# A fused attention and expert layer on one core: the first part reordered, pads and weights moved to SyncE's queue, expert rows fetched at other points of GpSimd's program

## The diff under test

In the first part each engine's program is put in another order: VectorE does the statistics of block f+2, then the router and the places of block f, then the norms and the shared expert; the normalising itself goes from VectorE to ScalarE (`Identity` with scale and bias); the router's ranking has one operation less (L623 to L629, 0.42 us each). The rows of zeros are written by SyncE with a register as address, in place of GpSimd's indirect transfers. The ten loads of attention weights are issued at every second tile. Semaphores are cleared in ranges. In the attention part, the two fetches of steps 2 and 3 become one ahead of the masks and one between the q and k additions, spread over steps 1 to 3; the weighting goes to step 3 and the adding ahead of the masks of step 0.

```diff
-                sp.wait_ge(s["raw_zero"], 1)
-                sp.dma_start(wraw[0:QL, :, 0:QR], group("L0_attn_w_dq_rope", QR)).then_inc(s["aw_in"], 16)
-                sp.dma_start(wraw[QL:P, :, QR:RC], group("L0_attn_w_dv", HG * VH)).then_inc(s["aw_in"], 16)
-                sp.dma_start(nraw[0:QL, 0], a["L0_attn_w_dq_nope"]).then_inc(s["aw_in"], 16)
-                sp.dma_start(nraw[QL:P, 1], a["L0_attn_w_dk_nope"]).then_inc(s["aw_in"], 16)
+                sp.wait_ge(s["pad_ready"], 1)
+                for e in range(NE):
+                    row = sp.value_load(pad_at[0:1, e:e + 1], min_val=0, max_val=NE * REG * P - P)
+                    sp.dma_start(xs_d[bass.ds(row, P), :], zero[:, :]).then_inc(s["pad_out"], 16)
...
+                weights = [(wraw[0:QL, :, 0:QR], group("L0_attn_w_dq_rope", QR)),
...
-                sp.wait_ge(s["xs_out"], 16 * (2 * NBLK * BT + NE))
+                    weights.append((wkraw[:, g, 0:QR].rearrange("p (h c) -> p h c", c=ROPE), wink[:, g * HG:(g + 1) * HG, NOPE:D]))
+
+                sp.wait_ge(s["xs_out"], 16 * (2 * NBLK * BT))
+                sp.wait_ge(s["pad_out"], 16 * NE)
...
                         sp.dma_start(ys_v[j], ty[:, j % RING, :]).then_inc(ty_out[j % RING], 16)
+                        if j == 0:
+                            sp.wait_ge(s["raw_zero"], 1)
+                        if j % 2 == 0 and j // 2 < len(weights):
+                            dst, of = weights[j // 2]
+                            sp.dma_start(dst, of).then_inc(s["aw_in"], 16)
...
                 rounding(0)
                 for f in range(NBLK):
-                    rounding(f + 1)
                     pool.wait_ge(s["slot_ready"], f + 1)
                     for t in range(BT):
                         for j in range(2):
                             nc.gpsimd.indirect_dma_start(xs_d[:, :], bass.IndirectOffsetOnAxis(ap=slot[:, j, tok(f, t):tok(f, t) + 1], axis=0),
                                                          xn_all[:, tok(f, t), :], None).then_inc(s["xs_out"], 16)
+                    rounding(f + 1)
                 pool.wait_ge(s["w_lo"], E1)
-                pool.wait_ge(s["pad_ready"], 1)
-                pool.wait_ge(s["zero_set"], 1)
-                for e in range(NE):
-                    nc.gpsimd.indirect_dma_start(xs_d[:, :], bass.IndirectOffsetOnAxis(ap=pad_at[:, e:e + 1], axis=0),
-                                                 zero[:, :], None).then_inc(s["xs_out"], 16)
                 nc.gpsimd.memset(raw, 0.0).then_inc(s["raw_zero"], 1)
...
+                def norm_apply(f):
+                    act.wait_ge(s["off_ready"], f + 1)
+                    for t in range(BT):
+                        nc.scalar.activation(xn_all[:, tok(f, t), :], xb[:, f % XB, t, :], ACT.Identity, bias=mean_off[:, f % 2, t:t + 1],
+                                             scale=rstd[:, f % 2, t:t + 1]).then_inc(s["xn_ready"], 1)
...
                 norm_rstd(0)
+                norm_apply(0)
+                norm_rstd(1)
                 split_x(0)
-                norm_rstd(1)
+                norm_apply(1)
                 rounded(0)
                 for f in range(NBLK):
-                    small(f)
                     if f:
                         nc.scalar.preload_act_table_set("natural_log_exp_and_others")
-                    small_exps(f)
+                    router_exp(f)
+                    squares(f, 0)
+                    if f + 1 < NBLK:
+                        split_x(f + 1)
+                    squares(f, 1)
+                    rms_exps(f)
                     if f + 2 < NBLK:
                         norm_rstd(f + 2)
-                    if f + 1 < NBLK:
-                        split_x(f + 1)
                     silus(f, 0)
                     split_n(f)
+                    if f + 2 < NBLK:
+                        norm_apply(f + 2)
                     silus(f, 1)
                     rounded(f + 1)
...
-                def norm_apply(f):
+                def norm_off(f):
                     dve.wait_ge(s["ln_rstd"], f + 1)
-                    for t in range(BT):
-                        nc.vector.tensor_scalar(xn_all[:, tok(f, t), :], xb[:, f % XB, t, :], mv[:, f % 2, t, 0:1], rstd[:, f % 2, t:t + 1],
-                                                ALU.subtract, ALU.mult).then_inc(s["xn_ready"], 1)
+                    nc.vector.scalar_tensor_tensor(mean_off[:, f % 2, :], mv[:, f % 2, :, 0], -1.0, rstd[:, f % 2, :], ALU.mult, ALU.mult).then_inc(s["off_ready"], 1)
...
-                def small_parts(f):
...
+                def router_logits(f):
...
+                    nc.vector.tensor_reduce(rmx[:, :], pa[:, :, A_ROUT:A_N], X, ALU.max).then_inc(s["rmax"], 1)
+                    dve.wait_ge(s["rmax"], f + 1)
+                    nc.vector.tensor_tensor(rd[:, :, :], pa[:, :, A_ROUT:A_N], rmx[:, :].unsqueeze(2).to_broadcast([P, BT, NE]),
+                                            ALU.subtract).then_inc(s["rdiff"], 1)
+
+                def rope_keys(f, q):
+                    if q == 0:
+                        dve.wait_ge(s["misc_ready"], f * SPB + 1)
+                    t = slice(q * NT, (q + 1) * NT)
+                    src = pa[:, t, A_KR:A_KR + ROPE]
+                    nc.vector.tensor_tensor(kcos[:, t, :], src, cst("cos").rearrange("p (t c) -> p t c", c=ROPE), ALU.mult).then_inc(s["kr_part"], 1)
+                    nc.vector.tensor_tensor(ksin[:, t, :].rearrange("p t (a c) -> p t a c", a=2),
+                                            src.rearrange("p t (a c) -> p t a c", a=2)[:, :, ::-1, :],
+                                            cst("sin").rearrange("p (t a c) -> p t a c", a=2, c=HALF), ALU.mult).then_inc(s["kr_part"], 1)
...
-                    chain(f, 4, nc.vector.tensor_tensor(req[:, :, :, :], other, own, ALU.is_equal))
+                    chain(f, 4, nc.vector.tensor_tensor(req[:, :, :, :], other, own, ALU.subtract))
                     tri = cst("tri").unsqueeze(1).to_broadcast([P, BT, NE * NE])
-                    chain(f, 5, nc.vector.tensor_tensor(rgt[:, :, :, :].rearrange("p t e f -> p t (e f)"),
-                                                        req[:, :, :, :].rearrange("p t e f -> p t (e f)"), tri, ALU.mult))
-                    chain(f, 6, nc.vector.tensor_tensor(req[:, :, :, :], other, own, ALU.is_gt))
-                    chain(f, 7, nc.vector.tensor_tensor(rgt[:, :, :, :], rgt[:, :, :, :], req[:, :, :, :], ALU.add))
-                    chain(f, 8, nc.vector.tensor_reduce(rank[:, :, :], rgt[:, :, :, :], X, ALU.add))
+                    flat = lambda x: x[:, :, :, :].rearrange("p t e f -> p t (e f)")
+                    chain(f, 5, nc.vector.scalar_tensor_tensor(flat(rgt), flat(req), 0.0, tri, ALU.is_equal, ALU.mult))
+                    chain(f, 6, nc.vector.scalar_tensor_tensor(flat(rgt), flat(req), 0.0, flat(rgt), ALU.is_gt, ALU.add))
+                    chain(f, 7, nc.vector.tensor_reduce(rank[:, :, :], rgt[:, :, :, :], X, ALU.add))
...
                 nc.vector.memset(run[0][:, :], 0.0).then_inc(s["run_ready"], 1)
                 norm_stats(0)
                 norm_stats(1)
-                norm_apply(0)
+                norm_off(0)
+                norm_off(1)
                 x_lo(0)
                 for f in range(NBLK):
-                    small_parts(f)
-                    if f + 1 < NBLK:
-                        norm_apply(f + 1)
                     if f + 2 < NBLK:
                         norm_stats(f + 2)
-                    small_norms(f)
+                    router_logits(f)
+                    rope_keys(f, 1)
                     router(f)
+                    pick(f)
+                    rope_keys(f, 0)
                     if f + 1 < NBLK:
                         x_lo(f + 1)
+                    small_norms(f)
+                    if f + 2 < NBLK:
+                        norm_off(f + 2)
+                    slots(f)
                     hidden(f, 0)
-                    pick(f)
+                    n_lo(f)
                     hidden(f, 1)
-                    n_lo(f)
-                    slots(f)
                     accumulate(f)
...
                 def n_transposes(f):
                     pe.wait_ge(s["nq_ready"], f * 2 + 2)
+                    pe.wait_ge(s["slot_ready"], f + 1)
                     if f:
-                        pe.wait_ge(s["slot_ready"], f)
                         pe.wait_ge(s["krt_ready"], f)
...
                 def positions(f):
                     pe.wait_ge(s["picked_ready"], f + 1)
                     pe.wait_ge(s["run_ready"], f + 1)
-                    pe.wait_ge(s["nl_ready"], f + 1)
+                    if f:
+                        pe.wait_ge(s["nl_ready"], f)
...
                 pe.wait_ge(s["wa_scaled"], 1)
                 small(0)
                 for f in range(NBLK):
-                    if f + 1 < NBLK:
-                        x_transposes(f + 1)
                     if f == 0:
```

(125 more changed lines are left out.)

## What the kernel has to compute

```python
xn = _layernorm(x, axis=-1)
x = x + attn(xn) + ffn(xn)

# ffn
probs = softmax(xf @ w_router)
top_vals, top_idx = top_k(probs, 2)
gates = top_vals / sum(top_vals)
out = sum over the two experts e of gate[e] * ((silu(xf @ w1[e]) * (xf @ w3[e])) @ w2[e])
out = out + silu(xf @ sw1) * (xf @ sw3) @ sw2

# attn
nq = _rms(x @ w_cq, g_qnorm);  ckv = _rms(x @ w_ckv, g_kvnorm)
gate = softmax((x @ w_gate).mean(axis=1))
idx = sort(top_k((x @ w_imp), 32))
a1 = _attn(q, k1, v1, causal=True)     # k1, v1 from ckv, k_rope
a2 = _attn(q, ks, vs, causal=False)    # from the 32 selected tokens
a3 = _attn(q, kw, vw, causal=True)     # from x
return (gate[0] * a1 + gate[1] * a2 + gate[2] * a3) @ w_proj
```

## The kernel as it stood

| | |
|---|---|
| profiled execution | 1545.36 us, span 1543.3 us |
| busy: TensorE, VectorE, ScalarE, GpSimd | 1360.0, 1175.7, 902.2, 774.1 us |
| granted TensorE clock, 60 to 120 us / 160 to 173 us / 250 to 331 us / 470 to 1500 us | 0.73 to 0.74 / 0.59 / 1.00 / 1.00 |
| accumulate (L671), first and last of 8 | 31.3 and 170.1 us |
| last tile's copy (L795) starts | 331.02 us |
| scatter (L417) x64, mean; pad (L423) x8, mean | 977 ns; 967 ns, one every 1.27 us |
| memset of the buffer for attention weights (L425) | 3.95 us |
| GpSimd's idle time ahead of the first mask of a step | 2.31 to 2.33 us |
| its idle time between the q and the k additions | 1.62 (g = 1), 1.82 us (g = 2, 3, 0) |
| steps from first mask to first mask, steady batch (912.00, 930.22, 948.01, 965.77, 983.71 us) | g = 1: 18.22, g = 2: 17.79, g = 3: 17.76, g = 0: 17.94 us |

### Profiler output for the unedited kernel

One profiled execution on the slowest core, in us unless ns is written; L12 is line 12 of the kernel. 1 busy time (PEld: TensorE's weight loads), 2 busy tenths in 40 slices (PEclk: granted clock), 3 DMA queues, 4 the chain that ended last, 5 costly groups with the idle time before them and its releaser, 6 DMA issues.

```text
span 1543.3 us, 41374 instructions
## 1 busy us (share of the span) xinstructions
PE 1360.0 (88%) x12036; PEld 1052.6 (68%) x12036; DVE 1175.7 (76%) x4337; ACT 902.2 (58%) x2398; POOL 774.1 (50%) x1217
## 2 busy tenths in 40 slices
PE   4566369967999999999999999999999999999996
PEld 3455257844677776777777777777777777777775
DVE  5665344437788888888888888888888888888883
ACT  4444134635566666666666656666666666666663
POOL 2444610204355556565655656555656565565654
PEclk9777589989999999999999999999999999999999
DMA  8333142223111010101010100001010101010000
GB/s 247 114 110 107 60 99 71 82 63 103 43 27 28 21 35 12 39 7 38 7 38 14 37 20 26 24 21 35 12 39 7 38 7 38 14 36 19 26 12 11
DMA packets 107296, 68.80 MB, mean 45 GB/s; under 512 B 31488, under 2 KB 98048, under 8 KB 107232
## 3 DMA queue, kind: packets, MB, share of 16 engines
q1 hardware_dynamic: 102880, 59.10, 13.8%
q0 software_dynamic: 4352, 8.92, 1.9%
HBM read 39.92 MB, written 27.66 MB: 44 GB/s over the span
## 4 chain that ended last, share of the span: by engine, by line
PE 33%; ACT 20%; issue 12%; POOL 10%; DVE 2%; POOLq 0%; SPq 0%; ACTq 0%; DMA 0%; DVEq 0%
ACT prob L1550 7%; PE dn L1372 6%; PE av L1372 6%; ACT qt L1545 6%; PE pj L1219 5%; POOL prob L1865 5%; PE sc L1345 3%; POOL yrow L1893 2%; PE mx L1388 2%; ACT qt L1519 2%; ACT vw L1505 2%; PE mx L1331 2%; PE sc L1346 1%; ACT kw L1519 1%; PE mx L1295 1%
## 5 line engine op out<-in xcount | busy, mean ns | idle before, releaser
L1865 POOL TENSOR_SCALAR_AFFINE_SELECT prob<-prob 128x256 f32<-128x256 f32 x512 | 228.6, 470 | 356.3 <-ACT prob L1550 355.8
L1703 DVE CUSTOM_DVE_ANT_0 junk<-mx,const 128x128 bf16<-128x128 f32 (+1 forms) x1024 | 303.3, 352 | 41.3 <-PE mx L1296 39.9
L1550 ACT ACTIVATE prob<-sc 128x384 f32<-128x384 f32 x512 | 235.2, 485 | 104.3 <-PE sc L1346 100.9
L1545 ACT COPY qt<-mx 32x256 f32<-32x256 f32 x256 | 92.8, 363 | 210.5 <-PE mx L1331 205.8
L1345 PE MATMUL sc<-qt,k 128*128 128x256 f32 x512 | 164.6, 403 | 16.0 <-ACT prob L1550 14.4
L1857 POOL TENSOR_TENSOR tok_k<-rcos_k,rsin_k 128x256 f32<-128x256 f32 x128 | 118.2, 945 | 112.7 <-DVE rsin_k L1646 112.7
L1345 PE MATMUL sc<-qt,kw 128*128 128x256 f32 x512 | 156.7, 388 | 0.0
L1372 PE MATMUL dn<-prob,const 128*32 128x128 f32 (+1 forms) x2048 | 138.9, 333 | 8.2 <-POOL prob L1865 5.8
L1665 DVE COPY qt<-pj 32x256 f32<-32x256 f32 x256 | 107.8, 421 | 13.8 <-PE pj L1225 5.9
L1670 DVE COPY kw<-pj 32x256 f32<-32x256 f32 x256 | 107.8, 421 | 8.0
L1372 PEld LDWEIGHTS dn<-prob,const 128*32 128x32 f32 x2048 | 59.1, 108 | 77.9 <-POOL prob L1865 30.8
(11 more groups left out here) (250 smaller groups left out, 3515.4 us busy)
## 6 DMA issues: line engine op xcount, KB each, us to landing
xin<-xs_d SPq DMA_DIRECT2D x71, 64.0 KB, 1.8
ys_d<-ty SPq DMA_DIRECT2D x71, 64.0 KB, 1.7
xt_d<-xhl SPq DMA_DIRECT2D x16, 256.0 KB, 2.6
nt_d<-nhl SPq DMA_DIRECT2D x16, 256.0 KB, 3.0
a_nt<-nt_d SPq DMA_DIRECT2D x16, 256.0 KB, 2.6
a_nk<-nt_d SPq DMA_DIRECT2D x16, 256.0 KB, 2.6
a_xt<-xt_d SPq DMA_DIRECT2D x16, 256.0 KB, 2.7
vc<-vs_d SPq DMA_DIRECT2D x256, 4.0 KB, 1.5
```

Source lines behind the costliest of these rows:

```text
L1545: nc.scalar.copy(qt[g % 2][D:P, i, :], mx[0][i * 32:(i + 1) * 32, 0:T]).then_inc(s["mrow"], 1)
L1550: nc.scalar.activation(prob[g % 2][:, i, j, :], sc[:, j, 0:TQ], ACT.Exp, scale=SCALE).then_inc(s["exp_done"], 1)
L1703: nc.vector.tensor_tensor_reduce(out=junk[:, n, 0:width], in0=bank[:, at:at + width], in1=cst("mask")[:, T - width:T], scale=1.0, scalar=- ...
L1865: ins = nc.gpsimd.affine_select(out=at[j], in_=at[j], compare_op=ALU.is_ge, fill=0.0, base=0, pattern=[[0, 2], [1, P]], channel_multiplier=-1)
```

## Timing with the edit

New time over old: 0.9845, so faster.

The kernel after took 1523.39 us (1520.84 to 1523.87, 4 runs), the kernel before 1546.22 us (1545.36 to 1549.67, 4 runs); the ratio is 0.9845, with a 95% interval from 0.9826 to 0.9864. It is faster by 1.5%, 22.8 us, inside the predicted range, but 9.4 us above the predicted time.

| stretch | before | after | change |
|---|---|---|---|
| start to the last accumulate | 170.15 | 180.97 | +10.8 |
| from there to the first tile load | 30.36 | 12.81 | -17.5 |
| from there to the last tile's copy | 130.51 | 131.60 | +1.1 |
| from there to the attention part | 9.04 | 3.03 | -6.0 |
| attention part | 1203.2 | 1192.8 | -10.4 |

What follows compares the result with a forecast made beforehand. Four stretches change, each set by what is waited for, not by one engine's busy time. First part +12, hand-over -17, semaphores -6, attention -22, with 1 for the tiles: 1514 us, range 1501 to 1526.

Steps and rivals of the forecast that it cites:

- The first part: Start to last accumulate: VectorE, in order, waits 3 to 4 us for the x block in blocks 1 to 5; 9 to 14 us lost.
- The periods: Router blocks before the tiles: 22.5 to 23.5 us for blocks 1 to 5 against 19.8, and 18 for the last two.
- The hand-over to the tiles: Last accumulate to first tile load: of 30.4 us about 14 remain, with early slots, SyncE's pads and moved weights; 16 to 17 saved.
- The weight loads among the tiles: In the tiles: the moved loads fit in SyncE's idle time, with 1 us counted for the tiles.
- Clearing the semaphores in ranges: Ahead of the attention part: clearing one by one fills most of a 9.3 us wait; ranges save about 6.
- The attention part: All 16 batches: GpSimd's work at new places falls into waits wide enough for it; 1.5 us a batch, 22 saved.
- steps 2 and 3 of a batch: Attention part: two fetches ahead of the last mask cost about 0.45 us in each of these steps, to be saved.
- step 0, where the loop doesn't return: Attention part, g = 0: the weighting and adding cost 0.6 us, to be saved; loop returns were not distinguished.
- The way to a slower kernel that was named: First-part stall grows to 6 us a block, attention steps stay at 17.8 as fetches delay additions: 1550 us; slower 0.03.

## Afterwards

### Why the prediction was right in direction and range, and 9 us too low

The kernel went from 1546.2 to 1523.4 us. The main cause of the gain is work that left the chain at three places. The first tile load comes 12.81 us after the last accumulate in place of 30.36: the last block's scatters end 2.1 us after it in place of 7.5, and SyncE then writes the pads (8.01 us), with no memset (3.95 us) and no weight loads (7.4 us) behind them. One clear of a range in place of 100 single clears takes 6.0 us less. And in the attention part GpSimd's fetches and additions no longer stand ahead of the last mask. This last change alone, put into the kernel before, took it from 1545.5 to 1517.5 us. Against it stand two losses: a first part 10.8 us longer, and about 17 us at the returns of VectorE's loop in the attention part. The sum is 22.8 us. The first two gains are read from the traces; no run has either of them alone.

- The first part was forecast 9 to 14 us longer, because VectorE, in order, would wait for an x block whose load had only just been issued. It is 10.8 us longer. The waits at blocks 1 to 5 are 3.5 to 5.4 us, and with VectorE's statistics of a block moved behind the small norms, to where the block has long been loaded, the kernel took 1507.9 in place of 1523.4 us. Part of that can be the clock: up to the last accumulate 0.81 was granted in that run and 0.75 without the move. The periods were forecast as 22.5 to 23.5 us for blocks 1 to 5 and 18 for the last two; from accumulate to accumulate they are 23.8, 22.4, 21.9, 22.7, 21.9 and then 18.5 and 16.1. The forecast's own periods add up to a loss of 10 to 15 us, not 9 to 14, and it had no term for the first accumulate, which comes 2.5 us later (33.8 against 31.3 us); the seven periods, 3.8 us shorter in sum than the middle of the forecast, made up for that, which is luck.
- The hand-over to the tiles was forecast at 16 to 17 us less; it is 17.5 less. The weight loads among the tiles fit in SyncE's queue nearly free: the tiles took 1.1 us longer, forecast 1.
- Clearing the semaphores in ranges was forecast at 6 us less; it is 6.0.
- The attention part was forecast at 22 us less and gave 10.4. This is the step that failed. Its mechanism, work moved into GpSimd's waits, held and was sized a little low: steps 2 and 3 of a batch fell by 0.53 and 0.51 us (0.45 forecast, though the two steps it was read from, 17.33 and 17.84 us, lie 0.51 apart), and step 0, where the loop doesn't return, by 0.67 (0.6 forecast), which is 1.7 us a batch, 27 over 16 (the forecast took 1.5 a batch, which is 24 over 16, and put 22). What the forecast had no term for is VectorE's instructions. The first part has 55 fewer of them, so that the loop over batches 1 to 14 begins at VectorE's instruction 1198 instead of 1253. At each of the 13 returns VectorE now starts its first operation 1.2 to 1.5 us late, because its program is fetched again: a packet starts 1.0 to 1.3 us after the branch back and VectorE goes on 2.77 to 3.06 us after it, in place of 0.29 to 0.33, and 66 more packets are fetched in all (100 against 34). So step 0 takes 18.4 to 18.7 us there in place of 17.26.
- That the place is the cause is shown from both sides. With 55 one-column memsets in a gap of VectorE, which put the loop back to 1253, the kernel after fell from 1523.4 to 1506.8 us and the packets to 34. With 73 in the kernel before, which put its loop at 1326, 128 instructions behind where the kernel after has it, that kernel rose from 1545.5 to 1564.3 us and the packets to 100.
- The way to a slower kernel that was named, the new fetches delaying the q and k additions, didn't happen: with GpSimd's part alone, in the kernel before, the steps took 18.22 (step 1, as before), 17.25, 17.26 and 17.27 us, and GpSimd, with a fetch or the weighting done between the two, still waited 0.5 to 0.6 us for VectorE ahead of the k additions. Nor did the two additions (1.99 us) ahead of the first mask of step 0 delay it.

The Trainium skill, "Runtime: NRT & Kernel Launch", section "Instruction fetch mechanics", says that fetching runs ahead in sequence and that a taken branch whose target is not in the window of two pages makes a fetch stall. The trace agrees that a return can stall: 1.2 to 1.5 us here, with packets fetched. By that page a block is 16 KiB, or 256 instructions, and the window 32 KiB for most engines. Here queue 14's packets are of 8192 bytes and only queue 8's of 16384, and the measurement decides: loops that begin at 1198 and at 1326 lie 128 instructions apart, so differently in blocks of 256, and stall alike. Which blocks stay in the engine, and so the exact rule for a place that is safe, stays open; only two places of the 128 were run.

### What to carry to other kernels

Where the program has a loop, a change of the number of instructions ahead of it can cost or give back about as much as the change itself: here, on VectorE, 16.6 us beside a change that is worth 22.8 (on other engines it wasn't tried). Compare the count of instruction packets on the page and the idle time of an engine ahead of its first instruction after each return (put down to "issue" where nothing else is late), and try a few dozen tiny instructions in an idle gap before judging a change. Price a moved instruction in an in-order engine by the latest thing that it waits for at its new place, here a load that lands 4.1 us after the accumulate that it hangs on. Work of an engine off the critical path can still stand ahead of the one short operation that the path needs; the gain is read by comparing steps that have it with steps that don't.

### What the runs showed of the hardware that was not expected

- A return of the loop costs VectorE 1.2 to 1.5 us more at one place in the program (46 of 128) and nothing more at another (101 of 128), with five packets of 8192 bytes for each return, the first of them while VectorE stands still. Counted over the kernel it is 16.6 us (after) or 18.8 us (before), over 1% of the time.
- The same row of VectorE that took 0.23 us before (a compare of 128x8, L687) took 3.94 us after (L703), from 184.41 us, as long as GpSimd's memset of 128x4608 beside it, which had started 0.02 us earlier. It cost nothing only because the pads ended later: VectorE's table of the tiles was written by 190.8 us, the pads were issued until 191.8. The Trainium skill, "SBUF — State Buffer", section "SBUF: two separate sides", says that VectorE and GpSimd share a pair of ports under an exclusive lock, that VectorE needs it for an operation in a 2-port perf mode (or with two SBUF inputs against a GpSimd operation that reads SBUF), and that the loser blocks for the other's whole instruction. The two rows agree with the blocking; no row shows the mode of the compare.
